# Softmax scaling, expert 0's weighting and the negated table on ScalarE, the pair sums of the attention on GpSimd

**Trace summary.** The page is one execution under the profiler, slowest core; times in us unless marked ns, Lnnn a source line. Parts: engine busy times, 40 slices in busy tenths (PEclk is TensorE's granted clock), DMA queues, the critical chain, the costliest instruction groups (busy, mean ns, idle before and its releaser), DMA issues.

```text
span 1969.5 us, 29309 instructions
## 1 busy us (share of the span) xinstructions
PE 1907.5 (97%) x8839; PEld 1542.5 (78%) x8839; DVE 1606.4 (82%) x2129; ACT 587.6 (30%) x687; POOL 735.0 (37%) x328
## 2 busy tenths in 40 slices
PE   3999998999999999999999999999999999999998
PEld 3888886777777777777777777777777777777777
DVE  6955777998888888888888888888888888888886
ACT  3134233332232222333223223322332233322321
POOL 3024453433333333333333333333333333333330
PEclk9999998999999999999999999999999999999999
DMA  4103111122222222222222222222222222222211
GB/s 125 44 22 91 34 69 43 64 101 81 85 82 80 83 85 82 79 84 85 85 85 85 80 81 84 85 85 85 85 85 85 85 85 84 80 81 85 83 58 45
DMA packets 46819, 153.51 MB, mean 78 GB/s; under 512 B 5381, under 2 KB 5506, under 8 KB 46410
## 3 DMA queue, kind: packets, MB, share of 16 engines
q1 hardware_dynamic: 46794, 153.17, 23.6%
HBM read 151.87 MB, written 1.28 MB: 78 GB/s over the span
## 4 chain that ended last, share of the span: by engine, by line
PE 92%; DVE 5%; DMA 1%; issue 1%; ACT 1%; DVEq 0%; SPq 0%
PE psum L1363 29%; PE psum L1364 29%; PE psum L1365 29%; PE psum L1424 2%; PE psum L1569 2%; DMA h<-x 1%; DVE work L944 1%; PE psum L1385 1%; DVE h L1211 0%; DVE h L1208 0%; DVE attn L1262 0%; DVE r_lo L924 0%; DVE bn L949 0%; DVE h L1197 0%; DVE r_lo L1051 0%
## 5 line engine op out<-in xcount | busy, mean ns | idle before, releaser
L1313 DVE SCALAR_TENSOR_TENSOR h<-psum,attn,h 125x512 f32<-125x512 f32 x819 | 605.3, 746 | 231.9 <-PE psum L1365 220.5
L1363 PE MATMUL psum<-w_hi,r_hi 128*125 128x512 f32 x1626 | 646.6, 398 | 6.5 <-DVE h L1280 4.4
L1364 PE MATMUL psum<-w_hi,r_lo 128*125 128x512 f32 x1626 | 647.6, 398 | 0.0
L1365 PE MATMUL psum<-w_lo,r_hi 128*125 128x512 f32 x1626 | 644.8, 397 | 0.0
L638 POOL TENSOR_TENSOR t_all<-raw 128x1024 f32<-128x1024 f32 x126 | 305.9, 2428 | 792.3 <-DVE unit_lo L924 669.9
L1363 PEld LDWEIGHTS psum<-w_hi,r_hi 128*125 128x125 f32 x1626 | 303.9, 187 | 86.6 <-issue 4.8
L1365 PEld LDWEIGHTS psum<-w_lo,r_hi 128*125 128x125 f32 x1626 | 302.5, 186 | 78.4
L1364 PEld LDWEIGHTS psum<-w_hi,r_lo 128*125 128x125 f32 x1626 | 302.8, 186 | 76.5
L1365 PE MATMUL psum<-unit_lo,r_hi 128*125 128x512 f32 x882 | 346.4, 393 | 0.0
L1363 PE MATMUL psum<-unit_hi,r_hi 128*125 128x512 f32 x882 | 346.2, 393 | 0.0
L1364 PE MATMUL psum<-unit_hi,r_lo 128*125 128x512 f32 x882 | 344.8, 391 | 0.0
(11 more groups left out here) (193 smaller groups left out, 1295.5 us busy)
## 6 DMA issues: line engine op xcount, KB each, us to landing
raw<-L_ffn_value_weight SPq DMA_DIRECT2D x252, 512.0 KB, 3.7
raw<-L_mix_w_qkv SPq DMA_DIRECT2D x3, 1024.0 KB, 16.3
raw<-L_gnn_Wr_t SPq DMA_DIRECT2D x3, 1024.0 KB, 7.9
raw<-L_gnn_Wl_t SPq DMA_DIRECT2D x3, 1024.0 KB, 5.7
raw<-L_ffn_value_weight SPq DMA_DIRECT2D x2, 1024.0 KB, 4.8
h<-x SPq DMA_DIRECT2D x5, 250.0 KB
xm<-x SPq DMA_DIRECT2D x1, 1250.0 KB
out<-xm SPq DMA_DIRECT2D x5, 250.0 KB
```

The source lines that it names most:

```text
L1313: dve.scalar_tensor_tensor(out=h[:, t, :], in0=bank_at(PAIR_BANK[name])[0:TP, :], scalar=weight(p, kind, t), in1=h[:, t, :], op0=ALU.mult, ...
L1363: pe.matmul(dest, lhs[0], rhs[0], start=start, stop=False, **more)
L1364: pe.matmul(dest, lhs[1], rhs[0], start=False, stop=False, **more)
L1365: return pe.matmul(dest, lhs[0], rhs[1], start=False, stop=stop, **more)
```

**Starting point.**

| what | before |
|---|---|
| median of 3 runs, us | 1971.2 (1970.58 to 1972.44) |
| the profiled execution: its time, us | 1971.28 |
| the profiled execution: its span, us | 1969.5 |
| TensorE busy | 1907.5 us, 97% |
| VectorE busy | 1606.4 us, 82% |
| ScalarE busy | 587.6 us, 30% |
| GpSimd busy | 735.0 us, 37% |
| chain that ended last | PE 92%, DVE 5%, DMA 1% |

**Computes.**

```python
diff = x[:, :, None, :] - positions[None, None, :, :]
distances = jnp.linalg.norm(diff, axis=-1)
interactions = scales / (distances + 0.1)
attn = jax.nn.softmax(interactions, axis=-1)
out = jnp.einsum('btn,btd,nde->bte', attn, x, value_weight)
return out @ out_W.T + out_b
```

**Modification.** ScalarE multiplies the exponentials by the reciprocal of their sum, then `h` by expert 0's attention, then writes the negated table. GpSimd adds the pairs of attention between T2 and T3. VectorE takes the reciprocal ahead of its first two subtractions, and keeps expert 1's weighted sums; expert 0's weighting no longer raises `tile_free`, so its counts start T lower. VectorE waits for the tables ahead of the unit that first uses them.

```diff
--- before.py
+++ after.py
@@ -234,6 +234,7 @@
         attn_both, attn_minus = (
             iota[0:TP, n * 2 * EXPERTS:(n + 1) * 2 * EXPERTS].bitcast(F32).rearrange("p (a n) -> p a n", a=2)
             for n in range(2))
+        attn_pairs = attn_t[:, 1:4:2, :].rearrange("p a (n e) -> p a e n", e=2)
         h = sb("h", [TP, T, D])
         xm_t = sb("xm", [128, T * BW])
         xm = xm_t[0:TP, :].rearrange("p (t n) -> p t n", t=T)
@@ -435,6 +436,9 @@
         dist_ready = sem("dist_ready")
         logits_ready = sem("logits_ready")
         exps_ready = sem("exps_ready")
+        a_rsum_ready = sem("a_rsum_ready")
+        attn_ready = sem("attn_ready")
+        first_scaled = sem("first_scaled")
         tile_full = sem("tile_full")
         tile_free = sem("tile_free")
         tail_full = sem("tail_full")
@@ -644,6 +648,10 @@
                 if name in ("T2", "T4"):
                     pool.wait_ge(t_ready, SUMS_B.index(name))
                 t_sum(name, left, right)
+                if name == "T2":
+                    pool.wait_ge(attn_ready, T)
+                    pool.tensor_tensor(attn_both[:, :, :], attn_pairs[:, :, 0, :], attn_pairs[:, :, 1, :], ALU.add)\
+                        .then_inc(pair_attn, 1)
             with pool.Fori(1, PAIRS) as p:
                 pool.wait_ge(block_loaded["B11"], p * 16 + 16)
                 pool.wait_ge(block_loaded["B12"], p * 16 + 16)
@@ -890,6 +898,15 @@
                 act.wait_ge(logits_ready, t + 1)
                 act.activation(attn_t[:, t, :], attn_t[:, t, :], ACT.Exp, bias=a_max[:, t:t + 1],
                                accum_out=a_sum[:, t:t + 1]).then_inc(exps_ready, 1)
+            act.wait_ge(exps_ready, T)
+            act.wait_ge(a_rsum_ready, 1)
+            for t in range(T):
+                act.activation(attn_t[:, t, :], attn_t[:, t, :], ACT.Copy, scale=a_sum[:, t:t + 1])\
+                   .then_inc(attn_ready, 1)
+            for t in range(T):
+                act.wait_ge(attn_ready, t + 1)
+                act.activation(h[:, t, :], h[:, t, :], ACT.Copy, scale=attn_t[:, t, 0:1]).then_inc(first_scaled, 1)
+            act.activation(attn_minus[:, :, :], attn_pairs[:, :, 0, :], ACT.Copy, scale=-1.0).then_inc(pair_attn, 1)
             for u in range(2, 7):
                 first_unit_hi(u)
             with act.Fori(1, PAIRS) as p:
@@ -1254,35 +1271,17 @@
                 dve.tensor_reduce(a_max[:, t:t + 1], attn_t[:, t, :], AX.X, ALU.max, negate=True)\
                    .then_inc(logits_ready, 1)
             s_lo()
+            dve.wait_ge(exps_ready, T)
+            dve.reciprocal(a_sum[:, :], a_sum[:, :]).then_inc(a_rsum_ready, 1)
             unit_lo_of(0, 0)
             unit_lo_of(1, 0)
-            dve.wait_ge(exps_ready, T)
-            link(dve.reciprocal(a_sum[:, :], a_sum[:, :]))
+
             for t in range(T):
-                ins = dve.tensor_scalar(attn_t[:, t, :], attn_t[:, t, :], a_sum[:, t:t + 1], None, ALU.mult)
-            link(ins)
-            pairs = attn_t[:, 1:4:2, :].rearrange("p a (n e) -> p a e n", e=2)
-            dve.tensor_tensor(attn_both[:, :, :], pairs[:, :, 0, :], pairs[:, :, 1, :], ALU.add)\
-               .then_inc(pair_attn, 1)
-            dve.tensor_scalar(attn_minus[:, :, :], pairs[:, :, 0, :], -1.0, None, ALU.mult).then_inc(pair_attn, 1)
-
-
-            for t in range(T):
-                dve.wait_ge(first_taken, t + 1)
-                dve.tensor_scalar(h[:, t, :], h[:, t, :], attn_t[:, t, 0:1], None, ALU.mult)\
-                   .then_inc(tile_free, 1)
-
-            def gather(before, expert):
-
-                for t in range(T):
-                    dve.wait_ge(tile_full, before + (t + 1))
-                    dve.wait_ge(tile_free, before + (t + 1 - T))
-                    dve.scalar_tensor_tensor(out=h[:, t, :], in0=expert_bank(t)[0:TP, :],
-                                             scalar=attn_t[:, t, bass.ds(expert, 1)], in1=h[:, t, :],
-                                             op0=ALU.mult, op1=ALU.add).then_inc(tile_free, 1)
-
-            gather(T, 1)
-            dve.wait_ge(pair_attn, 2)
+                dve.wait_ge(tile_full, T + t + 1)
+                dve.wait_ge(first_scaled, t + 1)
+                dve.scalar_tensor_tensor(out=h[:, t, :], in0=expert_bank(t)[0:TP, :],
+                                         scalar=attn_t[:, t, 1:2], in1=h[:, t, :],
+                                         op0=ALU.mult, op1=ALU.add).then_inc(tile_free, 1)
 
             def weight(p, kind, t):
 
@@ -1309,7 +1308,7 @@
                     elif not first:
                         dve.wait_ge(product_free, before + (last_of_tile(t) + 1 - NP))
                     else:
-                        dve.wait_ge(tile_free, T + t + 1)
+                        dve.wait_ge(tile_free, t + 1)
                     dve.scalar_tensor_tensor(out=h[:, t, :], in0=bank_at(PAIR_BANK[name])[0:TP, :],
                                              scalar=weight(p, kind, t), in1=h[:, t, :],
                                              op0=ALU.mult, op1=ALU.add).then_inc(product_free, 1)
@@ -1317,6 +1316,8 @@
             for u, los in enumerate(((3,), (4,), (5, 6), (7,), (8, 9), (10, 11), (12,))):
                 if u == 0:
                     unit_lo_of(2, 0)
+                if u == 5:
+                    dve.wait_ge(pair_attn, 2)
                 take_products(u, 0, 0, True)
                 for n in los:
                     unit_lo_of(n % 7, n // 7 * 7)
@@ -1679,7 +1680,7 @@
                 if not first:
                     pe.wait_ge(product_free, before + (last_product(name) + 1 - NP))
                 elif PAIR_BANK[name] < T:
-                    pe.wait_ge(tile_free, T + PAIR_BANK[name] + 1)
+                    pe.wait_ge(tile_free, PAIR_BANK[name] + 1)
                 else:
                     pe.wait_ge(dots_scaled, 2)
```

**Outcome.** Run time stayed within half a per cent, down by 0.26%.

| what | after |
|---|---|
| median, us | 1965.78 (1962.15 to 1968.73, 14 runs) |
| kernel before beside it, us | 1970.89 (1966.77 to 1972.68, 14 runs) |
| ratio | 0.9974, 95% interval 0.9966 to 0.9981 |
| the profiled execution: its time, us | 1963.56 |
| the profiled execution: its span, us | 1961.6 |

The kernel became 0.26% faster, about 5.1 us by the medians. The two profiled spans differ by more, 7.9 us, but 2.2 of that lie ahead of the change: VectorE's long reciprocal already starts at 342.42 before and at 340.24 after. Those 2.2 us are no part of the change: the profiled execution is itself 2.2 us under its kernel's median, and a kernel whose code is the same up to there (the last of the experiments) starts this reciprocal at 342.28.

What follows compares the result with a forecast made beforehand. The prediction took TensorE to set the end (92% of the last chain), so only its gaps counted: 4.4 + 2.3 + 1.1 = 7.8 us off 1971.2 gives 1963.4 us, between 1961.3 and 1967.5.

Steps and rivals of the forecast that it cites:

- The first wait goes: TensorE's 4.4 us gap for VectorE's weighted sum of expert 1 (L1280) disappears, saving 4.4 us.
- the 9.4 us: Time VectorE was said to save by the change; its lead over TensorE was to grow by less.
- The half clock behind it goes: Behind the first gap, 13 matmuls at granted clock 0.50 took 5.30 us; at 0.23 each, 2.3 us go.
- Half of the second wait goes: TensorE's 2.1 us gap for a product sum (L1313) one pair later, called VectorE's backlog, shrinks by 1.1 us.
- The slower side: GpSimd's 2.40 us value sums hold up VectorE's first subtractions, casts slip, gap returns: about 1976 us; slower 0.03.

Runs made afterwards that it cites:

- the last of the experiments: The changed kernel with GpSimd's sums T3 and T4 of the second pair over 4 columns in place of 1024: 1962.95 us, ratio 0.996.

**Why the prediction was right about the time, and where a step of it missed.**

The main cause: in the kernel before, VectorE's softmax scalings, pair sums and weightings stood behind GpSimd's value sums, and TensorE waited 4.4 us for the bank that VectorE freed late, then ran on at half clock. The change takes those operations out of GpSimd's way. With nothing moved and GpSimd's first sums merely held until VectorE was through, the kernel took 1965.87 us, the changed one 1965.78, the one before 1970.7 to 1970.9. In that run the five scalings took 1.07 us, against 7.31 before.

The forecast was 1963.4 us, from three terms of 4.4, 2.3 and 1.1; the median came to 1965.78.

- *The first wait goes, 4.4 us.* It went. ScalarE's new work was put at 4.6 us and measured 1.58 + 3.17 + 0.31 = 5.06; the weightings, five at 0.55 by estimate, took 0.63 from one to the next. It still fits ScalarE's idle time: the first sum of expert 1 ends 5.0 us ahead of TensorE. VectorE came to that sum 9.5 us earlier, close to the 9.4 us that the prediction counts as saved. That is luck: the 9.4 leaves out the pair sums, which also went (2.35 us), and the first two subtractions, which grew by 2.2.
- *The half clock behind it goes, 2.3 us.* The two terms together measured 7.25 us where 6.7 were forecast. Most of the difference is a window cut too early: the prediction counts slow matmuls up to 371 us, but 13 of them fill 365.70 to 371.38 us, 2.7 us more than 13 at 0.23.
- *Half of the second wait goes, 1.1 us: the step that failed.* The prediction took that wait for a backlog that VectorE brings along, so that time saved earlier would shorten it. The wait stayed at 2.05 us. VectorE idles 0.64 us for TensorE in the first pair in both traces, so the backlog was already empty. The wait arises behind that, where two subtractions of the second pair take 2.11 and 3.42 us beside two of GpSimd's sums. With those two sums cut to 4 columns the subtractions took 1.21 each, the wait was gone and the kernel took 1962.95 us, a gain over the changed kernel that the times alone leave unclear.
- *What no step had:* the clock. After the first wait was closed, the second one was followed by a granted clock of 0.50, 8 matmuls in 3.4 us where the kernel before has 15 at full clock, a loss of 1.6 us. 7.8 − 1.1 − 1.6 = 5.1, the difference of the medians; the closeness is partly luck, as the first two terms were forecast 0.55 too small, and the traces' own sum is 7.25 − 1.6 = 5.6.
- *The slower side, GpSimd's sums holding up VectorE's subtractions and the casts slipping.* The holding came: the first two subtractions take 4.54 us, 2.35 before, and the third 2.87, 1.21 before. It fell into the 5.0 us of slack, and cost nothing in this trace. In the trace with the two later sums cut small, whose first pair has the changed kernel's code, the first two took 6.78 us and the third 3.06, the slack was 2.8 us, and TensorE waited 0.6 us. So there is less room than one trace shows.

The prediction had one more thing wrong, which its forecast does not show. What it read as 7.31 us of scalings was mostly waiting, as 1.07 us are left with GpSimd held. It treated it as work that leaves VectorE with the operation. With the scalings alone moved the kernel took 1969.94 us and TensorE still waited 3.8 us: the two subtractions and the weightings took the time over (6.76 and 4.18 us, before 2.35 and 2.06), and the pair sums stayed at 2.50. With the scalings alone put back on VectorE it took 1967.14; the scalings then took 1.06 us, and GpSimd stood waiting for them. So the gain hangs on what stands beside GpSimd's sums, more than on any one operation.

The Trainium skill, "SBUF — State Buffer", section "Who interferes with whom", says that VectorE and GpSimd share a pair of ports under an exclusive lock, that VectorE contends for it with `tensor_scalar` in the modes that use two ports, and with an operation of two SBUF inputs against a GpSimd instruction that reads SBUF, and that "Issue order, not op shape, decides who blocks." The traces agree: 7.31 us against 1.07 for the same five scalings, and 6.76 against 2.35 for the same two subtractions once GpSimd's sum had started first. Where the two start 0.06 us apart the start shown does not tell the order: GpSimd's sum shows the earlier start both in the changed kernel, where it takes 3.51 us and the subtractions 4.54, and in the kernel with the two later sums cut small, where it takes 2.40 and they 6.78. The same section says that a VectorE instruction with at most one SBUF input outside those fast modes does not contend. Here expert 1's weighted sums, which read PSUM and one tile of SBUF, take 3.37 us for five while a GpSimd sum runs beside them, and 3.37 in the kernel before, where GpSimd was done.

**What to carry to other kernels.**

A group of short VectorE instructions that shows seven times its length beside a running GpSimd instruction, as here, is mostly wait and not work: moving it can hand the wait to its neighbours, unless they leave too or GpSimd is held. Try holding GpSimd first, which here was one line and gained as much as the whole change. And when one stall of TensorE is closed, look at the next one along, with the clock behind it: a wait that cost only its own length before may now cost more.

**What the runs showed of the hardware.**

- A wait of about 2 us may or may not be followed by a lower clock. After 2.05 us the next 3.4 us were granted 1.00 in the kernel before and 0.50 in the changed one, though TensorE had work without a gap behind both. With the five scalings alone moved to ScalarE the second wait (2.1 us) was followed by 1.00, with GpSimd's first sums held and nothing moved (2.5 us) by a mean of 0.55, and with the scalings alone put back on VectorE in the changed kernel (2.2 us) by a mean of 0.70. The two at 1.00 have a slow stretch some 20 us ahead, behind their first wait (0.50, and a mean of 0.69 with the scalings moved). The other three have none; the last of them has a first wait, of 1.77 us, but at 1.00 behind it. So what goes along with the full clock here is the earlier slow stretch and not an earlier wait by itself. What decides it was not tried.
- VectorE's delay behind GpSimd counts as busy time. Its five scalings are 7.31 us of "busy", and 1.07 with GpSimd held.
- GpSimd is delayed the same way: value sums of 2.40 us take 3.2 to 3.5 beside VectorE's subtractions, and 4.40 where the kernel before started two subtractions first.
